# Both layer norms' inverse deviations from one GpSimd power per sequence, in an audio tower with mixture of experts

## The diff under test

The first norm's power of sequence t and the second norm's power of sequence t-4 are taken by one GpSimd instruction over four values in iteration t, for t up to 67. Means, variances and powers of both norms lie in rings of eight slots (`mv`, `rr`). GpSimd's group-wise addition and power are gone, with their semaphores. VectorE's instruction that adds epsilon covers both norms. VectorE's group-wise logits and products of mean and deviation stand at the end of the iteration and no longer behind the first norm's variance. With the rings, the power waits for readers seven iterations back.

```diff
--- before.py
+++ after.py
@@ -133,7 +133,7 @@
     vm_lo = sb("vm_lo", [32, DZ])
     pads = sb("pads", [BLOCKS_ALL, TB, 2])
     zeros = sb("zeros", [128, J * DW])
-    half = sb("half", [128, SPG, 2])
+    half = sb("half", [128, 2, 2])
 
     h_w = sb("h_w", [128, DZ])
     h_bias = sb("h_bias", [128, DZ])
@@ -145,7 +145,6 @@
     p = sb("p", [128, 4, 2, PATCH])
     pT = sb("pT", [128, 256])
     h = sb("h", [128, 4, 2, DZ])
-    r1 = sb("r1", [128, 2])
     pt = sb("pt", [128, 2, PATCH])
     uk = sb("uk", [128, 2, 2])
     xyp = sb("xyp", [128, 2, 128], F32R)
@@ -159,11 +158,9 @@
     xn = sb("xn", [128, 4, 2, D])
     mr2 = sb("mr2", [128, 2 * SPG, 2])
     stats = sb("stats", [128, 2, 2, 6])
-    mv = sb("mv", [128, 2, 2])
-    mv2t = sb("mv2t", [128, 2 * SPG, 2, 2])
-    r2 = sb("r2", [128, 2 * SPG, 2])
-    vare2 = sb("vare2", [128, SPG, 2])
-    vare = sb("vare", [128, 2])
+    mv = sb("mv", [128, 8, 2, 2, 2])
+    vare = sb("vare", [128, 2, 2])
+    rr = sb("rr", [128, 8, 2, 2])
     npeak = sb("npeak", [128, 2])
     rtotal = sb("rtotal", [128, 2])
 
@@ -223,8 +220,6 @@
     x_ready = sem("x_normalized")
     st2 = sem("stats2_ready")
     mv2 = sem("mean_var2_ready")
-    ve2 = sem("variance2_ready")
-    r2_ready = sem("r2_ready")
     lg_kept = sem("logits_kept")
     block = ctx.enter_context(nc.Block())
 
@@ -347,25 +342,17 @@
         pool.wait_ge(set_dve, SET_DVE)
 
         for t in range(ITER):
-            g = routed(t, 7)
-            if g is not None:
-                pool.wait_ge(mv2, SPG * (g + 1))
-                if g >= 2:
-                    pool.wait_ge(x_ready, SPG * (g - 1))
-                pool.tensor_scalar(vare2[:], mv2t[:, seqs(g), :, 1], EPS, None, ALU.add).then_inc(ve2, 1)
-                pool.wait_ge(ve2, g + 1)
-                pool.tensor_tensor(r2[:, seqs(g), :], vare2[:], half[:], ALU.pow).then_inc(r2_ready, 1)
             sending = [(g, t - (SPG * g + 12)) for g in range(FILED) if 0 <= t - (SPG * g + 12) < 4]
             for g, quarter in sending:
                 if g == 0 and quarter == 0:
                     pool.wait_ge(filled, 16 * (5 + E))
                 routing.dispatch(pool, g, range(4 * quarter, 4 * quarter + 2))
-            if t < B:
-                n = t
-                pool.wait_ge(ve1, n + 1)
-                wait(pool, pt_ready, n)
-                wait(pool, r1lo_placed, n)
-                pool.tensor_tensor(r1[:], vare[:], half[:, 0, :], ALU.pow).then_inc(r_ready, 1)
+            if t < B + 4:
+                pool.wait_ge(ve1, t + 1)
+                wait(pool, pt_ready, t - 7)
+                wait(pool, r1lo_placed, t - 7)
+                wait(pool, x_ready, t - 11)
+                pool.tensor_tensor(rr[:, t % 8, :, :], vare[:], half[:], ALU.pow).then_inc(r_ready, 1)
             for g, quarter in sending:
                 routing.dispatch(pool, g, range(4 * quarter + 2, 4 * quarter + 4))
             g = filed(t, 11)
@@ -442,7 +429,7 @@
                 act.wait_ge(r_ready, n + 1)
                 wait(act, pt_tr, n)
                 for k in range(2):
-                    ins = act.activation(pt[:, k, :], p[:, n % 4, k, :], ACT.Copy, scale=r1[:, k:k + 1])
+                    ins = act.activation(pt[:, k, :], p[:, n % 4, k, :], ACT.Copy, scale=rr[:, n % 8, 0, k:k + 1])
                 ins.then_inc(pt_ready, 1)
             if 0 <= t - 1 < B:
                 n = t - 1
@@ -463,7 +450,7 @@
                     act.wait_ge(x_stored[n % 4], 32 * (n // 4))
                 for k in range(2):
                     ins = act.activation(xn[:, n % 4, k, :], h2[:, n % 8, k, 0:D], ACT.Identity,
-                                         bias=mr2[:, n % 8, k:k + 1], scale=r2[:, n % 8, k:k + 1])
+                                         bias=mr2[:, n % 8, k:k + 1], scale=rr[:, (n + 4) % 8, 1, k:k + 1])
                 ins.then_inc(x_ready, 1)
             e = expert(t, 5)
             if e is not None:
@@ -532,6 +519,7 @@
         blocks = ident[:, 0:32].rearrange("p (a b m) -> p b a m", b=2, m=MEM)
         dve.tensor_reduce(masks[:, 4:6], blocks, AX.XY, ALU.add)
         dve.memset(vmem[:].bitcast(F32), 0.0)
+        dve.memset(mv[:], 1.0)
         dve.wait_ge(set_act, 6)
         dve.wait_ge(set_dve, 10)
         dve.tensor_copy(h_bias[:, DX:DZ], row_r[:, 128:130])
@@ -580,23 +568,13 @@
                 n = t
                 dve.wait_ge(st1, n + 1)
                 for k in range(2):
-                    ins = dve.bn_aggr(mv[:, k, :], stats[:, 0, k, :])
+                    ins = dve.bn_aggr(mv[:, n % 8, 0, k, :], stats[:, 0, k, :])
                 ins.then_inc(mv1, 1)
                 dve.wait_ge(mv1, n + 1)
-                wait(dve, r_ready, n)
-                dve.tensor_scalar(vare[:], mv[:, :, 1], EPS, None, ALU.add).then_inc(ve1, 1)
-            g = routed(t, 7)
-            if g is not None:
-                dve.wait_ge(r2_ready, g + 1)
-                if g >= 2:
-                    dve.wait_ge(x_ready, SPG * (g - 1))
-                inverse = r2[:, seqs(g), :]
-                if g == 0:
-                    dve.wait_ge(routing.consts, NCONSTS)
-                dve.tensor_tensor(routing.logits[:].rearrange("p (s k e) -> p s k e", s=SPG, k=2), h2[:, seqs(g), :, D:DX],
-                                  inverse.unsqueeze(3).to_broadcast([128, SPG, 2, E]), ALU.mult).then_inc(lg_kept, 1)
-                dve.scalar_tensor_tensor(mr2[:, seqs(g), :], mv2t[:, seqs(g), :, 0], -1.0, inverse, ALU.mult, ALU.mult) \
-                    .then_inc(mr2_ready, 1)
+            if t < B + 4:
+                wait(dve, mv2, t - 3)
+                wait(dve, r_ready, t)
+                dve.tensor_scalar(vare[:], mv[:, t % 8, :, :, 1], EPS, None, ALU.add).then_inc(ve1, 1)
             g = routed(t, 8)
             if g is not None:
                 dve.wait_ge(lg_kept, g + 1)
@@ -634,8 +612,8 @@
                 dve.wait_ge(r_ready, n + 1)
                 wait(dve, xy_tr, n)
                 y = xyp[:, :, Y_AT:Y_AT + 16].rearrange("p k (s i c) -> p k s i c", s=4, i=2)
-                dve.tensor_copy(y[:, :, :, 0, 0], r1[:].unsqueeze(2).to_broadcast([128, 2, 4])).then_inc(rhi_ready, 1)
-                dve.tensor_tensor(uk[:], h[:, n % 4, :, DX:DZ], r1[:].unsqueeze(2).to_broadcast([128, 2, 2]),
+                dve.tensor_copy(y[:, :, :, 0, 0], rr[:, n % 8, 0, :].unsqueeze(2).to_broadcast([128, 2, 4])).then_inc(rhi_ready, 1)
+                dve.tensor_tensor(uk[:], h[:, n % 4, :, DX:DZ], rr[:, n % 8, 0, :].unsqueeze(2).to_broadcast([128, 2, 2]),
                                   ALU.mult).then_inc(uk_ready, 1)
             if 0 <= t - 3 < B:
                 n = t - 3
@@ -646,7 +624,7 @@
             if t < B:
                 n = t
                 dve.wait_ge(rhi_ready, n + 1)
-                dve.tensor_tensor(y[:, :, :, 1, 0], r1[:].unsqueeze(2).to_broadcast([128, 2, 4]),
+                dve.tensor_tensor(y[:, :, :, 1, 0], rr[:, n % 8, 0, :].unsqueeze(2).to_broadcast([128, 2, 4]),
                                   y[:, :, :, 0, 0].bitcast(F32), ALU.subtract).then_inc(r1lo_placed, 1)
                 dve.wait_ge(uk_ready, n + 1)
                 xs = xyp[:, :, X_AT:X_AT + 8].rearrange("p k (s i c) -> p k s i c", s=2, i=2)
@@ -654,15 +632,27 @@
             if 0 <= t - 3 < B:
                 n = t - 3
                 dve.wait_ge(st2, n + 1)
-                wait(dve, ve2, n // SPG - 1)
                 for k in range(2):
-                    ins = dve.bn_aggr(mv2t[:, n % 8, k, :], stats[:, 1, k, :])
+                    ins = dve.bn_aggr(mv[:, (n + 4) % 8, 1, k, :], stats[:, 1, k, :])
                 ins.then_inc(mv2, 1)
             if t < B:
                 n = t
                 dve.wait_ge(ukhi_ready, n + 1)
                 dve.tensor_tensor(xs[:, :, 1], uk[:].unsqueeze(2).to_broadcast([128, 2, 2, 2]), xs[:, :, 0].bitcast(F32),
                                   ALU.subtract).then_inc(xy_ready, 1)
+            g = routed(t, 7)
+            if g is not None:
+                dve.wait_ge(r_ready, t + 1)
+                if g >= 2:
+                    dve.wait_ge(x_ready, SPG * (g - 1))
+                slots = seqs(g + 1)
+                inverse = rr[:, slots, 1, :]
+                if g == 0:
+                    dve.wait_ge(routing.consts, NCONSTS)
+                dve.tensor_tensor(routing.logits[:].rearrange("p (s k e) -> p s k e", s=SPG, k=2), h2[:, seqs(g), :, D:DX],
+                                  inverse.unsqueeze(3).to_broadcast([128, SPG, 2, E]), ALU.mult).then_inc(lg_kept, 1)
+                dve.scalar_tensor_tensor(mr2[:, seqs(g), :], mv[:, slots, 1, :, 0], -1.0, inverse, ALU.mult, ALU.mult) \
+                    .then_inc(mr2_ready, 1)
             e = expert(t, 6)
             if e is not None:
                 ffn.low_rest(dve, e)

```

## The program it belongs to

```python
def layernorm(x):                       # used twice: before attention and before the experts
    m = mean(x, -1); v = var(x, -1)
    return (x - m) / sqrt(v + 1e-5)

h = (patches @ W1.T) @ W2.T + b2        # (64, 255, 192)
n1 = layernorm(h)                       # first norm
cat = concat(n1, memory)                # 8 memory rows
att = softmax((cat @ Wq) @ (cat @ Wk).T / sqrt(192))
h = h + (att @ (cat @ Wv)) @ Wo
n2 = layernorm(h)                       # second norm
logits = n2 @ w_router                  # top 2 of 8 experts, 16 groups of 1020 tokens, capacity 318
h = h + combine(relu(n2[e] @ wi[e]) @ wo[e])
```

## The kernel as it stood

| | |
|---|---|
| median of 3 runs | 1563.49 us (1562.54 to 1564.4) |
| the profiled execution | 1564.44 us, span 1562.7 us |
| TensorE (PE) busy | 1452.6 us, 93% |
| VectorE (DVE) busy | 1107.0 us, 71% |
| ScalarE (ACT) busy | 964.0 us, 62% |
| GpSimd (POOL) busy | 1151.6 us, 74% |
| TensorE granted clock, mean | 0.969 of full |
| first norm's power on POOL, 128x2, x64 | median 0.722 us |
| second norm's power on POOL, 128x8, x16 | median 1.672 us |

### One profiled run, no edit

One profiled execution on the slowest core, in us unless ns is written; L12 is line 12 of the kernel. 1 busy time (PEld: TensorE's weight loads), 2 busy tenths in 40 slices (PEclk: granted clock), 3 DMA queues, 4 the chain that ended last, 5 costly groups with the idle time before them and its releaser, 6 DMA issues.

```text
span 1562.7 us, 30922 instructions
## 1 busy us (share of the span) xinstructions
PE 1452.6 (93%) x9278; PEld 1408.4 (90%) x9278; DVE 1107.0 (71%) x3107; ACT 964.0 (62%) x2133; POOL 1151.6 (74%) x935
## 2 busy tenths in 40 slices
PE   5899999899993399999999999999999999999996
PEld 4798888788882399999999999999999999999996
DVE  2589889788887367676666666676767676666764
ACT  1578777677773256565666656565666666565653
POOL 2137877677777378888888888888888888888885
PEclk7899999999997599999999999999999999999998
DMA  1356866445432244445454545445444545445443
GB/s 41 116 143 125 148 131 128 89 78 93 86 83 64 82 84 92 106 95 104 93 106 96 101 98 102 104 92 107 93 104 95 104 98 100 106 92 106 95 104 49
DMA packets 171976, 153.64 MB, mean 98 GB/s; under 512 B 56499, under 2 KB 148530, under 8 KB 171811
## 3 DMA queue, kind: packets, MB, share of 16 engines
q0 software_dynamic: 60160, 63.58, 25.7%
q1 hardware_dynamic: 111650, 88.08, 21.8%
HBM read 56.90 MB, written 58.49 MB: 74 GB/s over the span
## 4 chain that ended last, share of the span: by engine, by line
PE 65%; DMA 0%; issue 0%; POOL 0%; SPq 0%; DVE 0%; ACT 0%; POOLq 0%
PE ps_hid L1431 31%; PE ps_y L1442 21%; PE ps_y L1444 9%; PE ps_xT L1416 4%; POOL out L1330 0%; DMA xrow<-normalized_tokens,tab 0%; DMA tab<-slot_table 0%; SPq L1299 0%; SPq L1296 0%; DVE xmain_lo L1374 0%; SPq L1304 0%; ACT xmain_hi L1339 0%; DVE xrest_lo L1375 0%; SPq L1294 0%; POOL xrow L1318 0%
## 5 line engine op out<-in xcount | busy, mean ns | idle before, releaser
L1330 POOL DMA_INDIRECT out<-yrow,tab x276 | 438.3, 1588 | 124.3 <-issue 101.1
L1442 PE MATMUL ps_y<-wout,hid_hi 128*128 128x384 f32 x1656 | 483.4, 362 | 0.0
L1318 POOL DMA_INDIRECT xrow<-normalized_tokens,tab x276 | 384.4, 1393 | 100.7 <-issue 71.7
L1395 DVE SCALAR_TENSOR_TENSOR hid_lo<-ps_hid,hid_hi 128x384 fp32r<-128x384 f32 x552 | 308.0, 558 | 197.1 <-ACT hid_hi L1360 197.1
L1444 PE MATMUL ps_y<-wout,hid_lo 128*128 128x192 f32 x1656 | 414.6, 250 | 0.0
L1360 ACT ACTIVATE hid_hi<-ps_hid 128x384 fp32r<-128x384 f32 x552 | 271.7, 492 | 221.2 <-PE ps_hid L1431 221.2
L1444 PEld LDWEIGHTS ps_y<-wout,hid_lo 128*128 128x128 f32 x1656 | 316.4, 191 | 0.0
L1442 PEld LDWEIGHTS ps_y<-wout,hid_hi 128*128 128x128 f32 x1656 | 311.1, 188 | 0.0
L1043 POOL DMA_INDIRECT slot_table<-entry,idx x224 | 226.6, 1012 | 67.2 <-issue 66.6
L1368 ACT ACTIVATE yrow<-ps_y,tab 128x192 f32<-128x192 f32 x276 | 116.5, 422 | 160.0 <-PE ps_y L1444 158.6
L1431 PE MATMUL ps_hid<-xmain_hi,wmain_hi 128*128 128x384 f32 x552 | 187.5, 340 | 2.1 <-DVE xrest_lo L1375 2.1
(11 more groups left out here) (286 smaller groups left out, 2716.6 us busy)
## 6 DMA issues: line engine op xcount, KB each, us to landing
wrest<-wi_rest_all SPq DMA_DIRECT2D x92, 384.0 KB, 3.0
out<-h SPq DMA_DIRECT2D x64, 192.0 KB, 4.4
normalized_tokens<-xn SPq DMA_DIRECT2D x64, 192.0 KB
p<-in_x SPq DMA_DIRECT2D x127, 64.0 KB
wo_all<-in_L_ffn_wo SPq DMA_DIRECT2D x8, 576.0 KB
xrow<-normalized_tokens,tab POOLq DMA_INDIRECT x276, 3.3
out<-yrow,tab POOLq DMA_INDIRECT x276
normalized_tokens<-xn SPq DMA_DIRECT2D x64, 64.0 KB
```

The source lines that it names most:

```text
L1318: pool.indirect_dma_start(xrow[:, b % 3, j, :], None, xs_dram, bass.IndirectOffsetOnAxis(ap=tab[:, b % 4, j, 0:1].bitcast(I32), axis=0), b ...
L1330: pool.indirect_dma_start(out, bass.IndirectOffsetOnAxis(ap=tab[:, b % 4, j, 0:1].bitcast(I32), axis=0), yrow[:, b % 2, j, :], None, bound ...
L1395: dve.scalar_tensor_tensor(hid[1][:, f, :], ps_h[:, f % 3, 0:TB], 0.0, hid[0][:, f, :].bitcast(F32), ALU.max, ALU.subtract).then_inc(h_lo, 1)
L1442: pe.matmul(ps_y[:, j, 0:2 * D], slots_f[0], wout[:, b % 2, f, :, :].rearrange("p h d -> p (h d)"), start=(f == 0), stop=False)
```

## Forecast, written ahead of the run

Up to about 480 us ScalarE's chain between scaled patches was taken to bound the loop, with GpSimd's late power deciding some iterations; TensorE bound the experts. 13 us less, 1 us back, gave 1551.5 us, 8 in 10 between 1545 and 1561.

## On the chip

The edit saved 0.79% of the run time.

The changed kernel takes 1552.11 us (median of 4 runs, 1552.02 to 1552.27), beside 1563.23 us for the kernel before in the same comparison. The ratio is 0.9921, 95% interval 0.9909 to 0.9933. The profiled executions differ by 12.2 us of span, 1562.7 and 1550.5 us.

What follows compares the result with a forecast made beforehand.

Steps and rivals of the forecast that it cites:

- the step holds pt for about 1.0 us in each of 13 iterations, 13 us: Sequence loop: without GpSimd's group-wise addition and power, ScalarE's scaled patches start about 1.0 us earlier in 13 iterations, 13 us less.
- a power over four values takes 1.04 us: GpSimd in the loop: estimated on a straight line between 0.73 us for two values and 1.67 us for eight.
- the longer power just fits: Other loop iterations: the added 0.31 us should just fit, the power ending at 346.68 with the next pt due at 346.65.
- The strongest way to the other side: Loop: no slack for the longer power, pt 0.31 us late in all 64 iterations, 20 us, time 1570 us; slower had 0.10.
- 1 us given back for ties: Allowance in the sum: 1 us taken off the 13 us gain of the loop, for ties.
- the end of the loop nets to nothing: Loop's end: new powers delay the last group's norm some 4 us, but VectorE does the previous group's placing meanwhile; net nothing.
- The sum of the forecast, 13 less 1: Whole kernel: 13 us won in the 13 loop iterations, less 1 us for ties, giving 1551.5 us.
- its first term: Sequence loop: 13 iterations with dispatches under way, each 1.0 us shorter without GpSimd's group-wise step, 13 us less.
- the ones to subtract: Losses set against the loop's gain: 1 us for ties, and nothing net at the end of the loop.

## Review

### Why the prediction was right on the time and off in several terms

**The outcome.** The change took 11.1 us off (1563.23 to 1552.11 us), and the forecast was 12 us off, 1551.5 us. The main cause is GpSimd's step once per group, an addition and a power over eight values, 2.2 to 2.9 us. With it gone, ScalarE's scaled patches no longer wait for the first norm's power once in four iterations. Thirteen such iterations took 7.42 to 8.14 us and now take 6.26 to 6.79 us, 17.1 us less in all. The runs show the cause. With the step alone put back in the changed kernel, on constant values that nobody reads, it took 1577.5 us, 25 us more, and the wait stood there again, 1.70 us in a late iteration. (That is more than the change had won, since each power in the changed kernel is 0.31 us longer as well.) With VectorE's logits moved alone, the kernel took 1562.2 us beside 1564.45 us, and all 15 waits (25.0 us) stayed.

**Step: the step holds pt for about 1.0 us in each of 13 iterations, 13 us. Right in kind, too small in size.** Seven late iterations gave 1.15 us each (7.42 to 6.27). The six early ones gave 1.5 us each, because there GpSimd's addition takes 0.96 us and not 0.28. (Of these 0.68 us only 0.35 us come back: VectorE's instruction below also makes the variance later, and such an iteration takes 6.55 us in the changed kernel and not 6.27.) Timeline of the kernel before:

```profile
268.31 0.95 DVE L862 TENSOR_TENSOR wi_rest_all<-raw_rest,wi_rest_all 64x768 fp32r<-64x768 f32 x1
268.40 0.96 POOL L355 TENSOR_SCALAR vare<-mv2t 128x8 f32<-128x8 f32 x1
269.44 1.67 POOL L357 TENSOR_TENSOR r<-vare,half 128x8 f32<-128x8 f32 x1
```

The addition starts beside a VectorE instruction that reads two tiles of SBUF, and ends only behind it. The forecast read its price in one group, behind the experts' weight loads, where no such instruction runs. With the step moved behind the first norm's power, the addition came some 4 us after the start of that VectorE instruction, and took 0.23 us in the same groups. Timelines of VectorE and GpSimd with the step so moved:

```profile
267.14 0.96 DVE L870 TENSOR_TENSOR wi_rest_all<-raw_rest,wi_rest_all 64x768 fp32r<-64x768 f32 x1
271.39 0.23 POOL L374 TENSOR_SCALAR vare<-mv2t 128x8 f32<-128x8 f32 x1
```

The Trainium skill, "GPSIMD Engine Reference", section "Key points", says that GpSimd's SBUF interfaces are shared with VectorE and contended for by its instructions with two SBUF inputs. The rows agree: 0.96 us beside such an instruction, 0.23 us apart from it. They agree once more with the step put back on constant values and a wait for its end behind it: there the last addition started beside another VectorE instruction of this kind, one of 2.29 us, and took 2.42 us. In all these cases it ended about 0.1 us behind VectorE's instruction. No run took the VectorE instruction itself away.

**Step: a power over four values takes 1.04 us. Right.** The median of 68 is 1.040 us; 0.72, 1.04, 1.36 and 1.67 us for two, four, six and eight values lie on a line, 0.16 us a value.

**Step: the longer power just fits. Right, by a hair.** In the changed kernel the power ended at 324.97 us and pt started at 325.00. With two values in the place of four (the second norm's inverse deviations left out), the whole kernel took 1549.2 us, 3 us less, and most of that lay in iterations 40 and 41, at a pause of GpSimd that is told of below: the other iterations gave 0.03 us each. With six values it took 1563.3 us, 11 us more, for the same 0.31 us, and pt waited for the power 49 times. So the slack is used up at four values. The strongest way to the other side, 0.31 us in all 64 iterations, would have come true in good part with two values more, though one iteration in four (6.63 us) has room for them: 6.52 us in nearly all, where 6.36 us is the mean with four.

**Step: 1 us given back for ties. Too small.** Between sequences 14 and 63 the iterations without a step gave back 2.4 us. Of these 1.0 us lie in iterations 40 and 41, at a pause of 5 to 6 us that GpSimd makes in iteration 40, and about 1.4 us are spread over the others (6.24 against 6.19 us behind a step, 6.29 against 6.26 us one further, and 0.3 us in iteration 30 alone).

**Step: the end of the loop nets to nothing. Wrong, 1.7 us.** Behind the last pt the routing of the last group waits for its inverse deviations. They came 20.1 us after that pt before, and 26.3 us after it now, since four powers of 1.04 us and two dispatches more lie ahead, in the place of one addition and one power of eight. VectorE does the previous group's placing meanwhile, as foreseen: from the last inverse deviations to the experts' first transposes the changed kernel takes 42.1 us, and the kernel before took 46.5 us. So 4.4 us are won back, as the forecast had it; what it had too small is the delay. VectorE waits for the deviations all the same, 1.95 us (2.12 us before). Timelines of VectorE and GpSimd, changed kernel:

```profile
474.38 2.29 DVE L1065 TENSOR_TENSOR is_run<-counter,slot 128x2048 bf16<-128x2048 f32 x1
478.62 0.23 DVE L652 TENSOR_TENSOR logits<-h,rr 128x64 f32<-128x64 f32 x1 [1.95 <-POOL rr L355]
...
475.01 2.50 POOL L1033 DMA_INDIRECT slot_table<-entry,idx  x1 [0.30 <-issue]
477.52 1.06 POOL L355 TENSOR_TENSOR rr<-vare,half 128x4 f32<-128x4 f32 x1
```

The delay is 6.2 us and not the 4 us of the forecast, and 6.2 less 4.4 leaves 1.7 us, with the figures rounded. One dispatch that starts beside VectorE's instruction over 2048 elements took 2.50 us in place of 0.97, which is 1.5 us of the difference. In all seven kernels where a dispatch starts beside that instruction, one of them is long, 1.8 to 3.1 us (2.88 us in the kernel before, where it lay behind the power), and it ends 0.84 to 0.97 us behind VectorE's instruction wherever it began. That speaks for VectorE's instruction holding it up; no run moved or removed either.

**Too small a gain and too small a give-back met.** 17.1 us won, less 2.4 in the loop, 1.7 behind it, 0.3 ahead of it and 0.5 in the experts' stage, are the 12.2 us between the two spans. The sum of the forecast, 13 less 1, came close to this since its first term (4.1 us) and the ones to subtract (3.9 us) were too small together. That the time was met to 0.6 us is luck; the mechanism was right.

**Work or place.** Was it the place ahead of the power that cost? With the step moved right behind the power, the kernel took 1562.1 us beside 1565.05 us: pt was on time in that iteration and 1.17 us late in the next. Four dispatches and a power fill 5.8 of GpSimd's 6.3 us in an iteration. A step of 2.2 us must show somewhere before the slack of 0.46 us an iteration has absorbed it, and that takes longer than one group. Moving the lump does not help, then; less work does, and so does spreading it. The change takes 2.2 us a group away and adds 4 x 0.31 = 1.2 us, spread so that no iteration is over its 6.3 us. That spreading counts by itself shows with six values: there GpSimd does 4 x 0.63 = 2.5 us a group more than with two, over the 2.2 us of the step that is gone, and still four late iterations took 26.1 us, against 26.5 us in the kernel before and 25.4 us in the changed one.

### What to carry to other kernels

An engine that is 74% busy on the mean can still set the pace where its work comes in lumps. Sum its time for one iteration, compare with the interval of the loop, and see whether the lump fits into what is left before the next deadline. If not, spread it as a few more elements in an instruction that is issued anyway. Before widening such an instruction, measure how far its end lies ahead of its reader: here 0.3 us more cost at most 3 us the first time and 11 us the second time. And read the price of a step at more than one place of the stage.

### What the runs showed of the hardware

- GpSimd's power costs by the value: 0.72 us for two in each of 128 partitions, 1.04 us for four, 1.36 us for six, 1.67 us for eight.
- A GpSimd addition over eight values took 0.95 to 1.06 us where it started together with a VectorE instruction of 0.96 us with two SBUF inputs, 2.42 us beside one of 2.29 us, and 0.23 to 0.29 us apart from them.
- With the group-wise step and a wait for its end put back, TensorE stood idle for about 2.5 us once per group; half clock followed in 4 of 13 cases, and the next iteration then took 1.6 us more (7.82 us). Without the wait, the pauses 0.6 us shorter, it followed in 1 of 13, and in none of the 13 of the kernel before.
- A dispatch that GpSimd held back until its power over eight values had ended started 0.80 us behind it, and without that wait 0.20 us.
- In iteration 40 GpSimd stands idle ahead of one dispatch, 5.15 us in the kernel before and 5.96 us in the changed one, with no releaser in the profile. In all eight kernels there is such a stretch (3.4 to 6.0 us), and the pt of that iteration comes late, 9.7 to 12.0 us behind its predecessor. TensorE is then idle for 3.5 to 5.8 us and its granted clock falls to 0.50, and the next iteration takes 7.8 to 9.1 us. The cause of the pause stays open; no run was made on it. The row of the changed kernel:

```profile
301.61 0.98 POOL L1033 DMA_INDIRECT slot_table<-entry,idx  x1 [5.96 <-issue]
```
